# Linear attention with a complex-valued layer: three transposes a chunk made of 32x32 blocks on VectorE and DMAs over DRAM

**Profile.** The page is one execution under the profiler, slowest core; times in us unless marked ns, Lnnn a source line. Parts: engine busy times, 40 slices in busy tenths (PEclk is TensorE's granted clock), DMA queues, the critical chain, the costliest instruction groups (busy, mean ns, idle before and its releaser), DMA issues.

```text
span 1245.9 us, 23371 instructions; the slowest of 8 cores (1240.8 to 1245.9 us)
## 1 busy us (share of the span) xinstructions
PE 1205.8 (97%) x8480; PEld 582.7 (47%) x8480; DVE 845.5 (68%) x1540; ACT 423.4 (34%) x738; POOL 288.3 (23%) x196
## 2 busy tenths in 40 slices
PE   4697999999999999999999999999999999999998
PEld 2343444444444444444444444444444444444444
DVE  5567676766766776676776676776676767755654
ACT  4564333333333332332333333332332332322211
POOL 5943212211212212212211221211221221221131
PEclk9899999999999999999999999999999999999999
DMA  9947564454464454464354455355455355433344
GB/s 220 170 107 176 153 153 104 126 153 104 126 153 106 123 153 112 118 153 117 118 148 121 113 148 138 102 143 119 120 144 140 104 138 119 79 92 102 70 135 135
DMA packets 225598, 160.51 MB, mean 129 GB/s; under 512 B 197712, under 2 KB 197968, under 8 KB 224976
## 3 DMA queue, kind: packets, MB, share of 16 engines
q1 hardware_dynamic: 222672, 150.64, 46.8%
q0 software_dynamic: 2816, 8.39, 4.2%
HBM read 85.59 MB, written 33.55 MB: 96 GB/s over the span
## 4 chain that ended last, share of the span: by engine, by line
PE 94%; DVE 3%; ACT 1%; issue 1%; DMA 0%; DVEq 0%
PE G L362 33%; PE G L370 18%; PE G L384 18%; PE G L380 9%; PE K L395 4%; PE C L404 3%; PE C L419 3%; PE C L414 2%; PE S L430 2%; PE S L362 1%; DVE st L558 1%; DVE st L559 0%; DVE xfm L654 0%; DVE nmr L564 0%; DVE res L627 0%
## 5 line engine op out<-in xcount | busy, mean ns | idle before, releaser
L270 POOL TENSOR_TENSOR res<-res,bias 128x1024 f32<-128x1024 f32 x64 | 150.5, 2351 | 907.9 <-DMA res<-x 907.9
L720 ACT ACTIVATE esc<-G 128x512 bf16<-128x512 f32 x248 | 148.0, 597 | 436.6 <-PE G L362 435.5
L588 DVE TENSOR_SCALAR esc<-esc 128x512 bf16<-128x512 bf16 x224 | 75.1, 335 | 286.8 <-ACT esc L720 285.3
L370 PE MATMUL G<-wv_sb,xfm 128*128 128x512 bf16 x1024 | 244.5, 382 | 4.6 <-DVE res L627 2.7
L384 PE MATMUL G<-wo_sb,afm 128*128 128x512 bf16 x1024 | 241.9, 379 | 0.0
L362 PE MATMUL G<-xfm,wk_sb 128*128 128x512 bf16 x992 | 235.6, 382 | 1.5 <-DVE xfm L636 1.5
L362 PE MATMUL G<-xfm,wq_sb 128*128 128x512 bf16 x992 | 236.2, 382 | 0.0
L599 DVE TENSOR_TENSOR sc<-C,const 128x1024 bf16<-128x1024 f32 x128 | 155.5, 1215 | 10.6 <-PE C L404 10.6
L728 ACT CAST vt<-G 128x512 bf16<-128x512 f32 x128 | 75.0, 586 | 253.1 <-PE G L370 253.1
L384 PEld LDWEIGHTS G<-wo_sb,afm 128*128 128x128 bf16 x1024 | 100.1, 98 | 121.0 <-issue 0.4
L362 PEld LDWEIGHTS G<-xfm,wk_sb 128*128 128x128 bf16 x992 | 97.3, 98 | 120.0 <-issue 5.0
(11 more groups left out here) (69 smaller groups left out, 916.6 us busy)
## 6 DMA issues: line engine op xcount, KB each, us to landing
xln<-x SPq DMA_DIRECT2D x64, 512.0 KB, 5.0
res<-x SPq DMA_DIRECT2D x64, 512.0 KB, 6.4
y<-res SPq DMA_DIRECT2D x64, 512.0 KB, 5.6
wk_sb<-wk POOLq DMA_DIRECT2D x8, 256.0 KB, 13.6
wq_sb<-wq POOLq DMA_DIRECT2D x4, 512.0 KB, 24.4
wv_sb<-wv POOLq DMA_DIRECT2D x2, 1024.0 KB, 18.0
wo_sb<-wo POOLq DMA_DIRECT2D x2, 1024.0 KB, 17.2
pk<-phk SPq DMA_TRANSPOSE x64, 3.3
```

What stands on the lines that cost most here:

```text
L270: gp.tensor_tensor(res[b % NR][:, :], res[b % NR][:, :], bias[:, :], ALU.add).then_inc(g_res, 1)
L370: mm = pe.matmul(bank[:, :], xfm[(c // MC) % 3][:, kc, cols(c)], wv[:, h, kc, :], start=(kc == 0), stop=(kc == 7))
L720: ac.activation(esc[n % 4][:, :], bank[:, :], AF.Exp)._wait_ge(p_qk, n + 1).then_inc(a_exp, 1)
```

**Starting point.**

| core 6 | before |
|---|---|
| TensorE matmuls | 1205.8 us busy, 8480 instructions |
| VectorE | 845.5 us busy |
| ScalarE | 423.4 us busy |
| GpSimd | 288.3 us busy |
| mean granted clock of TensorE | 0.995 |
| packets of the DMA queues | 225598, of which 197712 under 512 bytes |
| minimum of `esc` on VectorE, one of 224 | 335 ns |

**Task.**

```python
xn = layernorm(x)                              # x: [32, 2048, 1024] float32
q, k, v = xn @ Wq.T, xn @ Wk.T, xn @ Wv.T      # 16 heads of 64
pq, pk = elu(q) + 1, elu(k) + 1
# for every position t of a sequence, per head (causal)
S += pk_t[:, None] * v_t[None, :];  z += pk_t
out_t = (pq_t @ S) / (pq_t . z + 1e-5)
attn = out @ Wo.T + bo
# W_real, W_imag [512, 512] are unfolded from two small factors each
ffn = concat(xr @ W_real.T - xi @ W_imag.T, xr @ W_imag.T + xi @ W_real.T) + bias   # xr, xi: halves of xn
y = x + attn + ffn
```

**Change tried.**

`xn`, `phk` and `att` are no longer transposed by a DMA. VectorE transposes them in 32x32 blocks into `tx`, `tk` and `ta`, four DMAs move the blocks of each into a DRAM buffer, and one DMA brings them back transposed. In the transposed tiles the eight blocks of 128 features now lie side by side for every row, so that TensorE, as moving operand or as weights, reads every eighth element of 2 bytes. ScalarE's rectifier takes the place of VectorE's minimum in every group. Eight query groups of the second macro move from the slots before -1 to slots -1 to 2, two a slot, and the first slots become two fewer. `xd`, `att` and, past the first eight chunks, `xn` have one buffer.

```diff
-FIRST_SLOT = -13
+FIRST_SLOT = -11
...
+    way_x = nc.dram_tensor("way_x", [128, 1024], BF16).ap()
+    way_k = nc.dram_tensor("way_k", [128, 1024], BF16).ap()
+    way_a = nc.dram_tensor("way_a", [128, 1024], BF16).ap()
...
+        tx, tk, ta = (sb(f"t{i}", [128, E], BF16) for i in "xka")
+        xn = [sb("xn", [128, E], BF16), tx]
+        xfm = [sb(f"xfm{i}", [128, MAC, 8], BF16) for i in range(3)]
...
-        esc = [sb(f"esc{i}", [128, 512], BF16) for i in range(4)]
-        pk = [sb(f"pk{i}", [128, E], BF16) for i in range(2)]
+        esc = [sb(f"esc{i}", [128, 512], BF16) for i in range(3)]
+        pk = [sb(f"pk{i}", [128, 128, 8], BF16) for i in range(2)]
...
-        att = [sb(f"att{i}", [128, E], BF16) for i in range(2)]
-        afm = sb("afm", [128, 2, 8, 128], BF16)
+        att = sb("att", [128, E], BF16)
...
-        def group0(s):
-            return 4 * (s + 9) if s < -1 else 4 * (s + 5)
-        def has_groups(s):
-            return (-9 <= s < -1) or (s >= 3 and group0(s) < NQ)
+        def group(s, j):
+            if s < -7:
+                return -1
+            if s < -1:
+                return 4 * (s + 7) + j
+            if s < 3:
+                return 24 + 2 * (s + 1) + j // 2 if j % 2 == 1 else -1
+            return 4 * (s + 5) + j if 4 * (s + 5) < NQ else -1
         def last_bank(s):
-            return G[0] if is_chunk(s - 1) else S0
+            return G[0] if s >= -1 else S0
         def first_chunk(s):
-            return s + 13 if s + 13 < AHEAD else -1
+            return s + 11 if s + 11 < AHEAD else -1
...
-                    gp.tensor_tensor(xd[b % 2][:, :, :], f[:, 0:4, cols(b)], f[:, 4:8, cols(b)], ALU.subtract
-                                     ).then_inc(g_xd, 1)
+                    gp.tensor_tensor(xd[:, :, :].rearrange("p i t -> p t i"), f[:, cols(b), 0:4], f[:, cols(b), 4:8],
+                                     ALU.subtract).then_inc(g_xd, 1)
...
+                def to_dram(blocks, way, done):
+                    for g in range(4):
+                        sp.dma_start(way.rearrange("(q f) (i x) -> i f q x", f=32, x=256)[g],
+                                     blocks[32 * g:32 * g + 32, :].rearrange("f (q x) -> f q x", x=256)
+                                     ).then_inc(done, 16)
+
                 for s in range(FIRST_SLOT, NCH + 2):
-                    b = s - 1
+                    b, c, k = s - 1, s + 1, s + 9
                     if is_chunk(b):
-                        sp.wait_ge(d_att, 2 * b + 2)
+                        sp.wait_ge(d_ta, b + 1)
+                        if b >= 1:
+                            sp.wait_ge(l_aT[(b - 1) % 2], nth(b - 1))
+                        to_dram(ta, way_a, l_wa)
+                    if is_chunk(c):
+                        sp.wait_ge(d_tk, c + 1)
+                        if c >= 1:
+                            sp.wait_ge(l_kT[(c - 1) % 2], nth(c - 1))
+                        to_dram(tk, way_k, l_wk_)
+                    if is_chunk(b):
+                        sp.wait_ge(l_wa, 64 * (b + 1))
                         if b == 0:
                             sp.wait_ge(g_m, 12)
                         if b >= 2:
                             sp.wait_ge(p_out, 2 * (b - 2) + 2)
-                        sp.dma_start_transpose(afm[:, b % 2, :, :], att[b % 2][:, :]).then_inc(l_aT[b % 2], 16)
-                    c = s + 1
+                        sp.dma_start(afm[:, b % 2, :, :], way_a.rearrange("p (t i) -> p t i", i=8)
+                                     ).then_inc(l_aT[b % 2], 16)
                     if is_chunk(c):
-                        if c % MC == 0:
-                            sp.wait_ge(d_phi, 16 * (c // MC) + 8)
+                        sp.wait_ge(l_wk_, 64 * (c + 1))
                         if c >= 2:
                             sp.wait_ge(p_sd, c - 1)
-                        sp.dma_start_transpose(pk[c % 2][:, :].rearrange("p (i f) -> p i f", f=128),
-                                               phk[(c // MC) % 2][:, c % MC, :, :]).then_inc(l_kT[c % 2], 16)
-                    k = s + 13 if s < -9 else s + 9 if s >= -5 else -1
-                    if 0 <= k < AHEAD:
-                        sp.wait_ge(a_xn, k + 1)
-                        if k >= NX:
-
-                            sp.wait_ge(d_phi, 4 * k)
-                        load_x(k + NX)
-                    k = s + 9
+                        sp.dma_start(pk[c % 2][:, :, :], way_k.rearrange("p (t i) -> p t i", i=8)
+                                     ).then_inc(l_kT[c % 2], 16)
                     if k >= AHEAD and is_chunk(k):
-                        sp.wait_ge(a_xn, k + 1)
+                        sp.wait_ge(d_tx, k + 1 - AHEAD)
+                        if k > AHEAD:
+                            sp.wait_ge(l_xT[(k - 1) % 2], nth_x(k - 1))
+                        to_dram(tx, way_x, l_wx)
...
+                        sp.wait_ge(l_wx, 64 * (k + 1 - AHEAD))
...
                         if k >= 12:
                             sp.wait_ge(p_out, 2 * (k - 12) + 2)
                             sp.wait_ge(g_xd, k - 11)
-                        sp.dma_start_transpose(xfm[(k // MC) % 3][:, :, cols(k)], xn[k % 2][:, :]
-                                               ).then_inc(l_xT[k % 2], 16)
-                        if is_chunk(k + NX):
-                            load_x(k + NX)
+                        sp.dma_start(xfm[(k // MC) % 3][:, cols(k), :],
+                                     way_x.rearrange("p (t i) -> p t i", i=8)).then_inc(l_xT[k % 2], 16)
...
-                        mm = pe.matmul(bank[:, :], w[:, i, kc, :], xfm[m % 3][:, kc, :],
+                        mm = pe.matmul(bank[:, :], w[:, i, kc, :], xfm[m % 3][:, :, kc],
...
-                        mm = pe.matmul(bank[:, :], xfm[(c // MC) % 3][:, kc, cols(c)], wv[:, h, kc, :],
+                        mm = pe.matmul(bank[:, :], xfm[(c // MC) % 3][:, cols(c), kc], wv[:, h, kc, :],
...
-                        pe.matmul(bank[:, :], f[:, (4, 0)[h] + kc, cols(b)], m[:, kc, :], start=(kc == 0), stop=False)
+                        pe.matmul(bank[:, :], f[:, cols(b), (4, 0)[h] + kc], m[:, kc, :], start=(kc == 0), stop=False)
                     if h == 0:
                         pe.wait_ge(l_aT[b % 2], nth(b))
                     for ic in range(8):
-                        mm = pe.matmul(bank[:, :], afm[:, b % 2, ic, :], wo[:, h, ic, :], start=False, stop=(ic == 7))
+                        mm = pe.matmul(bank[:, :], afm[:, b % 2, :, ic], wo[:, h, ic, :], start=False, stop=(ic == 7))
...
-                            mm = pe.matmul(S[lo:lo + 64, o:o + 65], pk[c % 2][:, 64 * hd:64 * hd + 64],
+                            mm = pe.matmul(S[lo:lo + 64, o:o + 65], pk[c % 2][:, lo:lo + 64, pr],
...
-                    e = esc[n % 4]
-                    if m < 2:
-                        dv.scalar_tensor_tensor(dst, bank[:, :].rearrange("p (j t) -> p j t", t=CH), 1.0,
-                                                e[:, :].rearrange("p (j t) -> p j t", t=CH), ALU.add, ALU.min
-                                                )._wait_ge(a_relu, n + 1).then_inc(d_phi, 1)
-                    else:
-                        dv.tensor_scalar(e[:, :], e[:, :], 1.0, None, ALU.min
-                                         )._wait_ge(a_exp, n + 1).then_inc(d_min, 1)
-                        dv.scalar_tensor_tensor(dst, bank[:, :].rearrange("p (j t) -> p j t", t=CH), 0.0,
-                                                e[:, :].rearrange("p (j t) -> p j t", t=CH), ALU.max, ALU.add
-                                                )._wait_ge(d_min, n + 1 - 4 * AHEAD).then_inc(d_phi, 1)
+                    dv.scalar_tensor_tensor(dst, bank[:, :].rearrange("p (j t) -> p j t", t=CH), 1.0,
+                                            esc[n % 3][:, :].rearrange("p (j t) -> p j t", t=CH), ALU.add, ALU.min
+                                            )._wait_ge(a_relu, n + 1).then_inc(d_phi, 1)
...
-                    dv.tensor_copy(xfm[(k // MC) % 3][:, :, cols(k)], T.rearrange("p (i t) -> p i t", t=128)
+                    dv.tensor_copy(xfm[(k // MC) % 3][:, cols(k), :], T.rearrange("p (i t) -> p t i", t=128)
                                    )._wait_ge(p_xT, k + 1).then_inc(d_xfm, 1)
+
+                def blocks(out, of):
+                    return dv.transpose(out[:, :].rearrange("p (g t i) -> p g i t", g=4, i=8), of)
+
+                def blocks_x(k):
+                    if k == AHEAD:
+                        dv.wait_ge(p_xT, AHEAD)
+                    else:
+                        dv.wait_ge(l_wx, 64 * (k - AHEAD))
+                    dv.wait_ge(a_xn, k + 1)
+                    blocks(tx, xn[0][:, :].rearrange("p (i g f) -> p g i f", g=4, f=32)).then_inc(d_tx, 1)
+
+                def blocks_k(c):
+                    if c % MC == 0:
+                        dv.wait_ge(d_phi, 16 * (c // MC) + 8)
+                    if c >= 1:
+                        dv.wait_ge(l_wk_, 64 * c)
```

(200 more changed lines are left out.)

49 lines of the change are left out of this document (25 added, 24 removed).

**Forecast.** TensorE was taken to bound the steady state. From 1248.5 us, 7 us gained at the start, 2 us lost in slots that don't fit and 2 us lost at the end gave 1245.5 us, range 1236 to 1305.

**Outcome.** Slower: a run takes 149.1% more time than it did.

The kernel after takes 3110.22 us, the median of four runs (3108.73 to 3111.35), against 1248.47 us before: 2.4911 times as long, with a 95% interval of 2.4867 to 2.4954. The profiled execution has a span of 3108.3 us on the slowest core, core 2. All eight cores took the same, 3104.8 to 3108.3 us, at a mean granted clock of 0.735 to 0.739 (before: 0.994 to 0.998), where the page counts stretches without a record of the clock as full speed.

A forecast was written before the change was run, and what follows sets the result against it.

The forecast's parts named there:

- TensorE's matmuls constant: Steady state: TensorE, busy all 200 us from 600 to 800 us, sets slots of about 18.6 us, which nothing shortens.
- slower strided reads: Rarer way to slower: TensorE reads operands at a stride of 8 elements slower than packed ones; one chance in ten.
- Twice the time: Size given to slower strided reads: four groups of eight matmuls a chunk, each 1.9 us, doubled, add over 400 us.
- another 1024-element instruction: VectorE's three block transposes a chunk: estimated at 1.2 us each, taking its slot from 13.0 to about 15.3 us.
- The prediction's rival: Strongest way to slower: scattered-write transposes take 1.6 us, overdrawing some 60 slots by 0.2 to 0.3 us; about 1262 us.
- the last sum of a chunk: VectorE's sum behind the attended chunk's transpose: ends at 604.54 us, values start at 604.74; just fits, 2 us charged for misses.
- 2 us more at the end: Kernel's end: the attended chunk crosses a transpose and two DMAs instead of one of 2.7 us, costing some 2 us.
- the new order of the second queries: Kernel's start: second queries fill the first chunks' slots, where TensorE is idle, winning back about 5 us.
- the shorter order of the first slots: Kernel's start: the shorter order of the first slots wins about 2 us more.

**Why the prediction was wrong.**

**The step that failed: matmuls at a stride.** The prediction held TensorE's matmuls constant and gave slower strided reads one chance in ten, because no row of the trace before had such an operand. That is the main cause of the outcome. With nothing but the projections' moving operand put at a stride of 8 elements in the kernel before, it took 3041.46 us, 1794 of the 1862 us that the whole change costs. A matmul of 512 columns takes 0.90 us from start to start and not 0.216, and there are 256 groups of eight: 256 x 8 x 0.684 = 1401 us. In the trace after, a group of eight takes 7.29 us both at a granted clock of 0.50 (from 217.1 to 222.3 us) and at 1.00 (from 1559.4 to 1565.0 us), so the length of the strided matmul itself isn't the clock's doing.

**The guess at its size was too low by three quarters.** "Twice the time" for four groups a chunk was to add over 400 us. The factor is 4.2, and a second part was not in it: most of the packed matmuls behind a strided group run at the lower clock, eight values in 3.4 us and not 1.74. That is the other 1794 - 1401 = 393 us. Added up from start to start in the trace of the kernel before with the strided operand alone, the projections take 1384 us more than before and all other matmuls 410 us more, waits between them included. In a slot of after (47.8 us against 18.6) the four groups account for 21.9 us and the rest of TensorE's work for 7.3 us.

**What a page says of it.** The Trainium skill, "SBUF — State Buffer", in the note on cachelines in its section "Door 1: The DMA port swizzle", puts the free stride at 8 elements for bf16. The runs here contradict it for a moving operand: a matmul of 512 columns took 0.216 us packed, 0.225 us at a stride of 2, 0.45 us at 4 and 0.90 us at 8. What the same note says besides, that an access which crosses to a new line pays a penalty, fits the strides of 4 and 8.

**The transposes on VectorE were mis-sized.** Taken as another 1024-element instruction at 1.2 us, they measured 4.77 us. The prediction's rival, a transpose of 1.6 us, had the mechanism right, the last sum of a chunk delayed behind a transpose, and the size wrong: with the moving operand packed and everything else of the change kept, TensorE waited 4.1 us a slot for that sum and the kernel took 1810.95 us. Written packed, the same transpose took 1.245 us. The estimate was right for that pattern, and the scattered write, every eighth element, made it 3.8 times as long. In the kernel after, little of this shows, since TensorE's own work fills the slots: the wait for that sum comes five times, 21.5 us in all, four of them in the last slots, which hold no projections.

**Strided weights were not in the sum at all.** With moving operand and transposes both packed, the kernel still took 1325.53 us, 1.0627 times the time before (1.0608 to 1.0646). 0.71 us a chunk of that lies in the state, whose loads of 64 columns went from 110 to 214 ns behind matmuls of 65 columns: some 45 of 78 us. The other 33 us were not isolated. A slot became 0.91 us longer (19.50 against 18.59), so that the slots from the fifth chunk to the 61st bring 52 of the 78 us; the start brings 10 and the end 16, of which 7.7 are waits.

**The end was sized too low.** The two hops over DRAM landed in 1.8 and 2.7 us, for which the forecast counted 2 us more at the end. With moving operand and transposes packed, two of the last output products waited 2.95 and 4.74 us for the attended chunk, where the trace before has no such wait. In the kernel after, with the long transposes, they waited 7.5 and 7.4 us.

**The gain at the start did not show.** The forecast counted 5 us from the new order of the second queries and 2 us from the shorter order of the first slots. In the kernel after, strided groups make the first slots longer. With moving operand and transposes packed, the values of the first chunk started 10.4 us earlier than before (85.4 against 95.8 us), but those of the fifth, by when the moved groups are done, 10.0 us later (149.6 against 139.6). No run isolated the new order, so how much of that loss is its own, and how much comes from the strided weights and the transposes beside it, stays open.

**What to carry to other kernels.**

Before a layout is changed for the sake of a transfer, look at what TensorE streams: a moving operand in bf16 should have its columns next to each other, or at most 2 elements apart, since each doubling beyond that doubled the matmul. If an interleaved layout must be had, let it be the weights, with 512 columns behind each load, and not the moving operand or the weights of short matmuls. And an instruction's price is that of its access pattern, not of its element count: one look at the transpose with this very write would have found the 4.7 us.

**What was not expected of the hardware.**

- The price of a strided moving operand grows with the step in bytes: for 512 columns 0.225 us at 4 bytes, 0.45 us at 8 (3.60 us for eight from start to start) and 0.90 us at 16. Each of the three is 0.11 ns for a byte stepped over. Packed, that would come to 0.11 us, less than the 0.216 us that were measured, so packed columns are limited by something else.
- A strided matmul takes 0.90 us at a granted clock of 1.00 and at 0.50 alike, while packed ones behind it double when the clock is 0.50. With the strided operand alone TensorE was busy for 99% of the span, and the granted clock was 0.74 to 0.75 from 600 to 1200 us all the same; in the macros at a stride of 4 it stayed at 1.00.
- Matmuls at a stride of 8 did not bring the clock up either. With the strided operand alone, TensorE did little else from 20 to 254 us, and the eight packed values from 254.82 us still took 0.43 us each, the lower level; the next eight, from 258.71 us, took 0.216.
- Where the trace has no record of the clock, the page shows 1.00. In the kernel after that covers the first 203 us, in which packed matmuls took twice their time.
- VectorE's 32x32 block transposes of 1024 elements take 1.245 us written packed and 4.7 us written at every eighth element.
- A weight load of 128 columns went from 98 to 147 ns at the stride, one of 64 columns from 110 to 214 ns.
- GpSimd's difference of two halves, 512 elements, went from 1158 to 2520 ns when it read four neighbours out of every eight and wrote at a step of 128 elements; which of the two costs it was not tried.
